# A six-layer decoder kernel: turned sums and maxima moved to the sixth gap, a two-round loop, and a last stage in tiles of 128 tokens

**Profiler page.** The page is one execution under the profiler, slowest core; times in us unless marked ns, Lnnn a source line. Parts: engine busy times, 40 slices in busy tenths (PEclk is TensorE's granted clock), DMA queues, the critical chain, the costliest instruction groups (busy, mean ns, idle before and its releaser), DMA issues.

```text
span 1222.9 us, 30858 instructions
## 1 busy us (share of the span) xinstructions
PE 1104.8 (90%) x12262; PEld 770.9 (63%) x12262; DVE 716.5 (59%) x1732; ACT 572.3 (47%) x1028; POOL 445.2 (36%) x392
## 2 busy tenths in 40 slices
PE   4979899989989999799978888879999999789997
PEld 2646777767767777566645666546666666555654
DVE  5445566656656665247625666633555555488785
ACT  2443566556646555433314544526666666412211
POOL 5579999999999920111000000001111111000000
PEclk8959999999999999899979999989999999999998
DMA  7421221222122000300000000001000000000000
GB/s 188 141 83 50 94 83 57 76 97 83 48 83 83 20 8 2 112 1 1 1 1 2 2 0 0 1 1 40 26 25 25 25 25 13 1 1 0 23 19 19
DMA packets 23740, 47.66 MB, mean 39 GB/s; under 512 B 8311, under 2 KB 15412, under 8 KB 21092
## 3 DMA queue, kind: packets, MB, share of 16 engines
q1 hardware_dynamic: 20612, 25.19, 7.0%
q0 software_dynamic: 3040, 21.17, 4.7%
HBM read 44.51 MB, written 1.84 MB: 38 GB/s over the span
## 4 chain that ended last, share of the span: by engine, by line
PE 63%; issue 16%; DVE 16%; ACT 3%; POOL 1%; DMA 1%; SPq 0%; POOLq 0%; DVEq 0%; ACTq 0%
PE PS L563 6%; PE PS L556 5%; PE PO L580 4%; PE PS L1262 4%; PE PT L594 4%; PE PO L1275 3%; PE PT L1297 3%; DVE prob L1212 3%; PE PT L1089 3%; PE PO L1316 3%; PE PT L612 2%; PE PO L1310 2%; PE PS L1533 2%; PE PO L586 2%; PE PO L1134 2%
## 5 line engine op out<-in xcount | busy, mean ns | idle before, releaser
L794 DVE TENSOR_REDUCE prob<-PS 112x2 f32<-112x224 f32 (+1 forms) x256 | 158.5, 662 | 109.9 <-PE PS L563 94.2
L717 ACT ACTIVATE big<-PS 125x896 f32<-125x896 f32 x128 | 117.6, 918 | 128.6 <-PE PS L563 128.6
L556 PE MATMUL PS<-big,qm 32*112 32x487 f32 x512 | 141.8, 629 | 24.5 <-DVE prob L794 15.2
L228 POOL TENSOR_TENSOR tick_g<-tick_g 1x1 f32<-1x1 f32 x50 | 9.2, 185 | 384.3 <-PE PO L1122 132.6
L563 PE MATMUL PS<-qm,big 32*125 32x112 f32 (+1 forms) x2048 | 141.8, 277 | 0.4 <-issue 0.4
L563 PEld LDWEIGHTS PS<-qm,big 32*125 32x125 f32 (+1 forms) x2048 | 119.1, 181 | 1.8 <-issue 1.5
L1374 ACT ACTIVATE big<-PS 125x1792 f32<-125x1792 f32 x48 | 79.6, 1658 | 32.5 <-PE PS L1262 32.5
L1468 POOL TENSOR_TENSOR qm<-qT,pmask 128x224 f32<-128x224 f32 x32 | 17.9, 559 | 204.2 <-DVE qT L1451 204.2
L556 PEld LDWEIGHTS PS<-big,qm 32*112 32x112 f32 x512 | 36.4, 174 | 65.4 <-issue 43.8
L1691 POOL TENSOR_TENSOR m_raw<-f_up,f_down 128x1024 f32<-128x1024 f32 x20 | 59.3, 3014 | 5.7 <-DVE PO L323 5.6
L1691 POOL TENSOR_TENSOR m_raw<-m_raw,f_coef 128x1024 f32<-128x1024 f32 x20 | 60.2, 3011 | 0.0
(11 more groups left out here) (293 smaller groups left out, 2573.9 us busy)
## 6 DMA issues: line engine op xcount, KB each, us to landing
ctxT<-in_ctx SPq DMA_DIRECT2D x32, 375.0 KB, 3.1
f_down<-in_L_ffn_up_weights POOLq DMA_DIRECT2D x5, 1024.0 KB, 5.3
f_coef<-in_L_ffn_up_weights POOLq DMA_DIRECT2D x5, 1024.0 KB, 6.2
f_down<-in_L_ffn_down_weights POOLq DMA_DIRECT2D x5, 1024.0 KB, 5.0
f_coef<-in_L_ffn_down_weights POOLq DMA_DIRECT2D x5, 1024.0 KB, 4.8
f_up<-in_L_ffn_W_exp SPq DMA_DIRECT2D x1, 1024.0 KB, 7.2
f_turned<-in_L_ffn_W_con SPq DMA_DIRECT2D x1, 1024.0 KB, 5.8
X<-in_x SPq DMA_DIRECT2D x2, 448.0 KB, 4.4
```

Source lines behind the costliest of these rows:

```text
L556: last = pe.matmul(PS[0:T, g, 0:T + TC], q[rows, m, e, :], k[rows, m, e, :], start=True, stop=True)
L717: act.activation(prob2[:, e, g:g + 2, :, :].rearrange("p r c q -> p r (c q)"), PS[0:KT, g:g + 2, 0:NB2 * T], ACT.Exp).then_inc(s("x_probs" ...
L794: last = v.tensor_reduce(nm2[:, m, e, g:g + 2, 16 * (1 - e) + part], PS[0:T, g:g + 2, lo:hi], AX.X, ALU.max, negate=True)
```

**Timings so far.**

| What | Before |
| --- | --- |
| Time, median of 3 runs | 1222.83 us (1222.51 to 1230.88) |
| Profiled execution: own time, span | 1224.68 us, 1222.9 us |
| PE, DVE, ACT, POOL busy | 1104.8, 716.5, 572.3, 445.2 us |
| Mean granted TensorE clock | 0.962 |
| 72.5 to 490 us, about the second stage: PE, DVE, ACT, POOL busy | 391.65, 248.92, 234.02, 354.21 us of 417.50 |
| 1055 to 1222.9 us, about the last stage: PE, DVE, ACT busy | 147.79, 125.73, 35.09 us of 167.90 |
| GpSimd's first copy into the ring inside the fold (L887) | at 110.90 us, for a transpose at 171.84 us |
| One fold stage of GpSimd after it, from its first product to the next stage's first | 111.94 to 129.19 us |
| Quantizing operation over 112 x 704 (L1495, L1501, L1503, L1504), mean | 893 ns |

**Task.**

```python
# x: (16, 112, 256), ctx_1024: (16, 375, 256); 16 heads of 16
x = x + L0_attn(layernorm(x))
# second stage: L0_xattn(layernorm(x), ctx)
dots, dots_aux = q @ k.T * scale, q @ ka.T * scale
out = softmax(dots) @ v * (1 - sigmoid(g)) + softmax(dots_aux) @ va * sigmoid(g)
x = x + out @ Wo + bo
x = x + L0_ffn(layernorm(x))          # butterfly weights, gelu
x = x + L1_attn(layernorm(x))
x = x + L1_xattn(layernorm(x), ctx)
# last stage: L1_ffn(layernorm(x)), FF = 704
def fp4_quant_dequant(x):             # blocks of 16 along the last dim
    scale = maximum(max(abs(xb)) / 6.0, 1e-12)
    return GRID[searchsorted(MID, abs(xb / scale))] * sign(xb) * scale
def fp4_linear(x, w):
    return einsum('bsk,nk->bsn', fp4_quant_dequant(x), fp4_quant_dequant(w))
x = x + fp4_linear(silu(fp4_linear(xn, w_gate)) * fp4_linear(xn, w_up), w_down)
```

**Patch.** In the second stage the transposes of the maxima of round r and of the weighted sums of round r - 1 are issued after the sixth unit of scores (index 5) instead of after the seventh, and VectorE shifts the queries ahead of its maxima of the seventh unit. The loop has two rounds a turn and runs six times; the ring of GpSimd's rows has two buffers, and its fold stages are spread over the rounds accordingly. The last stage takes 14 tiles of 128 tokens across the borders of sequences, written out without a loop: SyncE copies X by DMA into the new layout, the quantized tokens are transposed straight from xnall into a ring of eight sequences, and the result goes to the output from the new layout. GpSimd has no part in it any more. Of the functions of the last stage only the new lines are shown.

```diff
-OUT = ((0, 6), (6, 11), (11, 14), (14, 16))
+NM = B * T // 128
+OUT = ((0, 5), (5, 8), (8, 11), (11, 13), (13, 14))
...
             for r in range(-1, 3):
-                body(r, r % 4)
+                body(r, r % 2)
                 if r < 0 and after_first:
                     after_first()
-            with engine.Fori(0, (B - 4) // 4, 1) as c:
-                for i in range(3, 7):
-                    body(c * 4 + i, i % 4)
+            with engine.Fori(0, (B - 4) // 2, 1) as c:
+                body(c * 2 + 3, 1)
+                body(c * 2 + 4, 0)
             for r in range(B - 1, B + 2):
-                body(r, r % 4)
+                body(r, r % 2)
...
-                        last = pe.transpose(PH[:, k * T:(k + 1) * T], xn[:, (turn + 1) % 4, k * 128:(k + 1) * 128], ident[0:T, 0:T])
+                        last = pe.transpose(PH[:, k * T:(k + 1) * T], xn[:, 1 - par, k * 128:(k + 1) * 128], ident[0:T, 0:T])
                     last.then_inc(s("x_xtr"), 1)
...
+                if has(r):
+                    at_least(pe, "x_max", r * NU + 4)
+                    at_least(pe, "x_o", (r - 2) * 8 + 8)
+                    maxima(r, 0)
+                if has(r - 1):
+                    at_least(pe, "x_vals", r * 3 + 2 if has(r) else B * 3)
+                    turned(r - 1, 0)
 
                 unit(r, par, 6)
                 if has(r - 1):
                     at_least(pe, "x_xnT", r + 2)
                     at_least(pe, "x_oTc", r - 1)
                     queries(r + 1, 0)
-                if has(r):
-                    at_least(pe, "x_max", r * NU + 4)
-                    at_least(pe, "x_o", (r - 2) * 8 + 8)
-                    maxima(r, 0)
-                if has(r - 1):
-                    at_least(pe, "x_vals", r * 3 + 2 if has(r) else B * 3)
-                    turned(r - 1, 0)
...
                 if has(r - 2):
                     v.tensor_copy(oT[:].rearrange("p k t -> p (k t)"), PH[:, KD * T:2 * KD * T]).then_inc(s("x_oTc"), 1)
-                maxima(r, 6)
                 if has(r):
                     shifted(r, par, 0)
+                maxima(r, 6)
                 if has(r - 1):
                     outputs(r - 1, 0)
                 maxima(r, 7)
...
-                gp.tensor_copy(xn[:, b % 4, :], xnall[0:T, b, :]).then_inc(s("x_xs"), 1)
+                gp.tensor_copy(xn[:, b % 2, :], xnall[0:T, b, :]).then_inc(s("x_xs"), 1)
                 gp.tensor_tensor(X[:, b, :], X[:, b, :], x_bo[:], ALU.add).then_inc(s("x_xb"), 1)
 
-            for b in range(4):
+            for b in range(2):
                 rows(b)
             fold.load(0)
             fold.load(1)
             fold.column()
             gp.wait_ge(s("x_tables"), 1)
             done = 0
-            for b in range(4, B + 1):
-                while done * (B - 3) < NF * (b - 3):
+            for b in range(2, B + 1):
+                while done * (B - 1) < NF * (b - 1):
                     fold.stage(done)
                     done += 1
                 if b < B:
-                    gp.wait_ge(s("x_xtr"), b - 3)
+                    gp.wait_ge(s("x_xtr"), b - 1)
                     rows(b)
...
+        gated = big[:, 256:256 + FF]
+        hid = big[:, 1024:1024 + FF]
+        prod = big[:, 1792:1792 + FF]
         qwork = [big[:, 2560 + i * 1024:2560 + (i + 1) * 1024] for i in range(2)]
+        hqT = big[:, 6656:6656 + 6 * 128].rearrange("p (t q) -> p t q", t=6)
+        RING = 8 * T
+        xqT = big[:, 7424:7424 + KD * RING].rearrange("p (k q) -> p k q", k=KD)
+        rows8 = [w.rearrange("p a b -> p (a b)").rearrange("p (i d) -> p i d", d=D) for w in (f_turned[:], f_coef[:])]
+        def rows(i):
+            return rows8[i // 8][:, i % 8, :]
+        def pieces():
+            for b in range(B):
+                lo = b * T
+                while lo < (b + 1) * T:
+                    hi = min((b + 1) * T, (lo // 128 + 1) * 128)
+                    yield b, slice(lo - b * T, hi - b * T), lo // 128, slice(lo % 128, lo % 128 + hi - lo)
+                    lo = hi
+        def need(i):
+            return (128 * i + 127) // T
+        def fresh(i):
+            return range(need(i - 1) + 1 if i else 0, need(i) + 1)
         def blocks(ap, n):
             return ap[:, 0:n * BLK].rearrange("p (n e) -> p n e", e=BLK)
+        hwork = [blocks(q, NQB) for q in qwork]
         def p6_tensor(pe):
+            def tokens(i):
+                els = fresh(i)
+                pe.wait_ge(s("m_tokens"), (els[-1] + 1) * NQX)
+                if i > 0:
+                    pe.wait_ge(s("m_xT"), i)
+                for n, b in enumerate(els):
+                    for k in range(KD):
+                        at = (k * len(els) + n) * T
+                        last = pe.transpose(PO[:, 1, at:at + T], xnall[0:T, b, k * 128:(k + 1) * 128], ident[0:T, 0:T])
+                last.then_inc(s("m_tr"), 1)
+            def product(i, gu, h):
+                at = 128 * i % RING
                 for k in range(KD):
+                    last = pe.matmul(PS[:, 2 * gu + h, 0:FH], xqT[:, k, at:at + 128],
+                                     m_wgu[gu][:, k, h * FH:(h + 1) * FH], start=k == 0, stop=k == KD - 1)
                 return last
+            def gate(i):
+                pe.wait_ge(s("m_xT"), i + 1)
+                if i > 0:
+                    pe.wait_ge(s("m_h"), i * 2)
+                product(i, 0, 0)
+                product(i, 0, 1).then_inc(s("m_g"), 1)
+            def up(i, h):
+                product(i, 1, h).then_inc(s("m_u"), 1)
+            def turn(i):
+                pe.wait_ge(s("m_hid_v"), i * NQX + NQX)
+                for q in range(NTD):
+                    n = min(128, FF - q * 128)
+                    last = pe.transpose(PT[0:n, q // 4, (q % 4) * 128:(q % 4 + 1) * 128], hid[:, q * 128:q * 128 + n], ident[:])
                 last.then_inc(s("m_htr"), 1)
+            def down(i):
+                pe.wait_ge(s("m_hT"), i * 2 + 1)
+                if i > 0:
+                    pe.wait_ge(s("m_x"), i)
+                for q in range(NTD):
+                    if q == 4:
+                        pe.wait_ge(s("m_hT"), i * 2 + 2)
+                    n = min(128, FF - q * 128)
+                    last = pe.matmul(PO[:, 0, 0:D], hqT[0:n, q, :], m_wd[0:n, q, :], start=q == 0, stop=q == NTD - 1)
                 last.then_inc(s("m_out"), 1)
             tokens(0)
             gate(0)
             up(0, 0)
             up(0, 1)
             tokens(1)
+            for i in range(NM):
+                if i + 1 < NM:
+                    gate(i + 1)
+                    up(i + 1, 0)
+                turn(i)
+                if i + 1 < NM:
+                    up(i + 1, 1)
+                if i + 2 < NM:
+                    tokens(i + 2)
+                down(i)
         def p6_scalar(act):
+            def tokens(i):
+                els = fresh(i)
+                at, n = els[0] % 8 * T, len(els) * T
+                act.wait_ge(s("m_tr"), i + 1)
+                act.activation(xqT[:, :, at:at + n], PO[:, 1, 0:KD * n].rearrange("p (k q) -> p k q", k=KD),
                                ACT.Copy).then_inc(s("m_xT"), 1)
...
         def p6_vector(v):
+            def hidden(i):
+                for h in range(2):
+                    if h == 0:
+                        v.wait_ge(s("m_silu"), i + 1)
+                    v.wait_ge(s("m_u"), i * 2 + (h + 1))
+                    v.tensor_tensor(prod[:, h * FH:(h + 1) * FH], PS[:, 2 + h, 0:FH], gated[:, h * FH:(h + 1) * FH],
                                     ALU.mult).then_inc(s("m_h"), 1)
                 for k in range(NQX):
                     if k == 0:
+                        v.wait_ge(s("m_h"), i * 2 + 2)
                     else:
+                        v.wait_ge(s("m_hid_v"), i * NQX + k)
+                    if k == NQX - 1 and i > 0:
+                        v.wait_ge(s("m_htr"), i)
+                    quantize_step(v, k, blocks(prod, NQB), blocks(hid, NQB), m_rs[:, 0:NQB],
+                                  m_sc[:, 0:NQB], *hwork).then_inc(s("m_hid_v"), 1)
+            def add(i):
+                if i == 0:
+                    v.wait_ge(s("m_rows"), 16 * len(list(pieces())))
+                v.wait_ge(s("m_out"), i + 1)
+                v.tensor_tensor(rows(i), PO[:, 0, 0:D], rows(i), ALU.add).then_inc(s("m_x"), 1)
             hidden(0)
...
+            for b, tok, i, at in pieces():
+                sp.wait_ge(s("c_x"), b + 1)
+                sp.dma_start(rows(i)[at, :], X[tok, b, :]).then_inc(s("m_rows"), 16)
+            flat = out.rearrange("b t d -> (b t) d").rearrange("(i p) d -> p i d", p=128)
             for lo, hi in OUT:
-                sp.wait_ge(s("m_x"), hi + 1)
-                sp.dma_start(out[lo:hi].rearrange("b t d -> t b d"), X[:, lo:hi, :]).then_inc(s("stored"), 16)
+                sp.wait_ge(s("m_x"), hi)
```

(59 more changed lines are left out.)

**Outcome.** Change in run time: -2.8%.

| | Before | After |
| --- | --- | --- |
| Time, median of 4 runs | 1225.15 us (1222.51 to 1230.88) | 1190.36 us (1184.39 to 1196.85) |
| Ratio to before, 95% interval | | 0.9723 (0.9674 to 0.9772) |
| Profiled execution: time, span | 1224.68, 1222.9 us | 1189.29, 1187.2 us |

The change makes the kernel 2.8% faster. The spans of the two profiled executions differ by 35.7 us. Three stretches, bounded by the first transposes of the second, the third and the last stage, show where. The first fence is the kernel before, the second the kernel after: stretch, its length, busy time and instruction count of each engine, TensorE's granted clock (PEclk), DMA share and GB/s.

What follows compares the result with a forecast made beforehand. The last stage was taken as bound by a VectorE-TensorE cycle, the second by TensorE's waits and loop returns. 1222.8 - 17 - 11 + 4 gives 1199 us, 1198 with the chance of cheap returns; range 1188 to 1208.

Steps and rivals of the forecast that it cites:

- Fewer, larger steps in the last stage: Last stage: fourteen steps of 9.14 us replace sixteen of 9.04, only the transposes growing; 17 us less.
- the beginning of the stage: Last stage: the prologue was forecast to stay as before, with no change in time.
- The copies of X into the new layout: Row copies for the last stage: land during the fifth stage and its end, before the first addition asks for them.
- The transposes moved into the wait: Second stage: moved transposes fit TensorE's 0.90 us wait after the sixth unit; 0.7 us in 15 or 16 rounds, 11 us less.
- GpSimd's rows, in a ring of two: Second stage: rows staged two deep instead of four come some 10 us before they are needed.
- The returns of the loop: Second-stage loop: five returns, each between nothing and 2.9 us, taken at 2 us, against 5.8 us for two; 4 us more.
- 5.8 us for the two old returns: Second stage before: TensorE's loop turns cost 1.65 and 4.16 us at the four-round loop's two returns.
- the chance of cheap returns: Second-stage loop: returns may cost nothing if the shorter body is held; lowers the forecast from 1199 to 1198 us.

**Why the time came out within the forecast, and which step missed.**

The prediction was 1198 us, in a range of 1188 to 1208; the kernel took 1190.36 us. Outright: of the 34.8 us between the medians, 14.5 to 16 us went by two steps fewer in the last stage, about 10 us by filling TensorE's wait in the sixth gap, and about 7 us by a loop body short enough that its instructions are not fetched again; about 4 us of the profiled difference are TensorE's clock in stages that the change leaves alone. That the time stayed inside the range is in part luck: the forecast for the loop's returns was off by about 11 us, more than the 10 us from 1198 to the lower bound, and the last stage made up for some of it by giving less than forecast.

**Fewer, larger steps in the last stage: right, with a small overestimate.** The step had to keep its length, since VectorE's and the products' sizes per partition stay, and grow only by the transposes. It went from 9.04 to 9.11 us (9.14 forecast); VectorE's big operations lasted 0.89 us on 112 and on 128 partitions. 17 us were forecast. With the new last stage alone in the old kernel, the stage took 143.7 us instead of 159.7, 16.0 us less; in the changed kernel 145.2 us, 14.5 less. The rest went at the beginning of the stage, which the forecast took as unchanged. After the change (stretch, length, busy time and count of each engine, granted clock, DMA share and GB/s):

```profile
1042.00:1057.70 15.70, 11.35 (x35) 6.79 (x36) 7.30 (x12) 3.69 (x5) 0.00 (x0) 0.89 0.01 1
1057.70:1067.80 10.10, 10.10 (x36) 6.70 (x36) 6.96 (x12) 1.99 (x4) 0.00 (x0) 0.83 0.00 1
1067.80:1177.00 109.20, 101.94 (x422) 67.99 (x420) 88.86 (x144) 22.90 (x46) 0.00 (x0) 1.00 0.04 14
```

The prologue, the products ahead of the first step, took 15.7 us and the first step 10.1 us, at granted clocks of 0.89 and 0.83; before, the prologue took 13.6 us and the first step 9.0 at 1.00. The two are not one effect. All four profiles with the new last stage show a first step of 10.1 to 10.5 us, but with that stage alone in the old kernel the prologue ran at 1.00 and took 13.8 us. What lowers the clock in the first step is open: TensorE's idle time ahead of it, 2.55 us, is nearly that of before, 2.46. The copies of X into the new layout were in time, as forecast: the last was issued by 1035.4 us and such copies took some 2 us to land, and the first addition came at 1067.7 us.

**The transposes moved into the wait: right.** The forecast was 0.7 us in 15 or 16 rounds, 11 us. The rounds went from 24.76 to 24.21 us, the wait of 0.9 us ahead of the seventh unit to 0.34. With the transposes put back, and all else left changed, the rounds were 0.64 us longer and the stage 10.3 us. The 0.72 us between the starts of the transposes and of the next unit were not all to be had: the transposes began 0.45 us after the start of the products ahead of them (L588 before, L589 after), and the unit in their place begins 0.54 us after it, so 0.09 us stay. GpSimd's rows, in a ring of two, were in time, as forecast: the closest copy began at 110.49 us for a transpose at 120.99.

**The returns of the loop: the step that failed.** The forecast allowed that a shorter body might be held and its returns cost nothing, but charged five returns of 2 us against two of 1.65 and 4.16, 4 us more. They cost 0.17 to 0.22 us each. So the term was not a loss of 4 us but a gain of about 7: with four rounds a turn put back into the changed kernel, the two rounds with a return lasted 27.75 and 28.15 us instead of 24.2, and the loop 6.9 us longer. The old stall was a fetch. The traffic shows that the body was fetched: the instruction queue moved 32 packets, 0.52 MB, from 200 to 452 us in the kernel before, 30 packets in the changed kernel with four rounds a turn, and one packet in 236 us with two. A round is 352 products and 349 weight loads on TensorE; at two rounds a turn they stayed with the engine, at four they came from memory in each turn.

The moments of the packets tie the waits to it. These are the DMA engines of the kernel before around its two returns, from 252 to 257 and from 352 to 360 us, in 40 slices each (busy share in tenths, then GB/s):

```profile
DMA  0110100000004000000000000000000000000400
GB/s 0 66 66 0 66 0 0 0 0 0 0 0 131 0 0 0 0 0 0 0 0 0 0 0 0 0 0 0 0 0 0 0 0 0 0 0 0 131 0 0
```

```profile
DMA  0000000495997998999971020000000000000030
GB/s 0 0 0 0 0 0 0 123 369 205 451 451 328 532 410 369 532 369 369 410 287 41 0 82 0 0 0 0 0 0 0 0 0 0 0 0 0 0 82 0
```

The lone bursts at 253.5 and 256.6 us, and at 356.6 and 359.6 us, are packets of the instruction queue, which moved two in each of these windows; the first products after the returns started at 256.44 and 359.62 us. In all six long returns (two in the kernel before, two with four rounds a turn put back, two with the new last stage alone in the old kernel) the first product started 2.9 to 3.3 us after such a packet. The waits of 4.16 and 4.30 us are those in which this packet moved late, 2.2 and 2.4 us after the start of the output products ahead of the return, against 0.4 us before it to 0.3 us after it in the other four; until just then a 1 MB load of GpSimd's fold had kept the DMA engines busy. That the load held the packet back was not tested. The error was to carry the price of a return over from the long body to the short one, when the price hangs on the body's length. The loop of the last stage before was a sign that was there to read: its returns cost no more than a wait of 0.34 us.

The Trainium skill, page "Runtime: NRT & Kernel Launch", section "Instruction fetch mechanics", states that each engine has a small instruction memory, 2048 instructions for TensorE, refilled in blocks of 16 KiB or 256 instructions, and that a taken branch to a target outside the current window of two such blocks stalls until the target is fetched. The trace agrees on the block, 0.52 MB in 32 packets being 16 KB a packet, and on the stall at a body of four rounds. It does not agree on a window of two blocks, which are 512 instructions: the two-round body, 2 x 701 = 1402 products and weight loads, returned without a fetch, and there the measurement decides. With the Trainium skill's 2048 for TensorE in place of the two blocks, an estimate from the counts above is that two rounds, 1402 instructions, fit, and four, 2804, do not; the counts leave out instructions for semaphores and registers.

**More than the wait is lost at a long return.** The round with the second return before was 5.66 us longer than its neighbour (346.87 to 377.29 against 24.76 us), though the wait was 4.16 us: the first pair of products after it took 1.15 us instead of 0.66, at a granted clock of 0.50, the lower of its two levels, from 359.62 to 363.0 us. In the changed kernel with four rounds a turn the same shows at 2.57 us of wait: 1.16 us for the pair, a clock of 0.52 from 347.5 to 351.0 us, a round 4.03 us longer. After the wait of 1.65 us the clock stayed at 1.00. So the forecast's 5.8 us for the two old returns was low as well; by the lengths of the rounds they cost 1.56 + 5.66 = 7.2 us.

**The sum.** Forecast: 17 + 11 - 4 = 24 us less, and 1 us more for the chance of cheap returns. In the two profiled executions: 14.5 for the last stage, 16.8 for the second, where the two parts undone one at a time give 10.3 and 6.9, and 4.0 for the clock in between; with 0.4 us ahead of the second stage this is the 35.7 us between the spans.

**What to carry to other kernels.**

A loop's return has no fixed price. Before a body is lengthened or cut, count its instructions per engine and look at the instruction queue inside the loop: steady packets in a loop that has run once meant here that the body was fetched anew in each turn, and a body half as long paid next to nothing. In a chain of fixed length per tile, filling the partitions to 128 saves whole steps; and work moved between two gaps of one engine gains only as long as the gap that it leaves stays longer than the other engine's work on the unit ahead of it.

**What the runs showed of the hardware that was not expected.**

- A body of 2 x 701 products and weight loads on TensorE returned for 0.17 to 0.22 us with one instruction packet in 236 us; one of twice the length paid 1.6 to 4.3 us a return and moved about 3 packets of 16 KB a round.
- At each of the six long returns the first product started 2.9 to 3.3 us after a packet of the instruction queue; where the packet moved late, just behind a 1 MB load, the wait was 4.2 to 4.3 us instead of 1.6 to 2.6.
- After a wait of 2 to 4 us at a return TensorE's granted clock fell as well: at once after the waits of 2.57, 4.16 and 4.30 us (0.50 to 0.52 for about 3.4 us; 1.15 to 1.16 us for a pair of products instead of 0.66), and about 1 us after the end of one of 2.16 us (0.58 from 247.97 to 251.2 us; 1.20 us for four products that take 0.70 at full clock). After the waits of 1.61 and 1.65 us it stayed at 1.00.
- The same code between the second and the last stage took 549.6 to 555.9 us in the five profiled executions, with granted clocks that differ: about half a per cent of the whole time that no change of the kernel explains.
